# Carrying the last three tiles' down projection and half of the token chain over the joint between passes

## The chip, the cores and the metric

The kernel runs on one core of a Trainium2 chip. The metric is the device time of one execution in microseconds; beside the timed runs there is one profiled execution. Differences are told against the median of three timed runs.

## What is computed

Four samples (B = 4) go through one block each, in three parts:

```python
h = tok(x, W)                      # patches of 16 with stride 8, real FFT, linear map to 64
...
h = concatenate([h, txt], axis=1)
h = h + attn(layernorm(h), ...)    # one head of 64, relative bias, softmax over all tokens
h = h + ffn(layernorm(h), ...)     # causal attention of 4 heads and 2 key heads with rope, then experts
...
# the experts of ffn, per token:
probs = softmax(flat @ router_w.T);  tp, ti = top_k(probs, 2);  tp = tp / (sum(tp) + 1e-9)
for e in range(8):
    hh = silu(flat @ w1[e].T) * (flat @ w3[e].T)
    out = out + weights[:, e:e + 1] * (hh @ w2[e].T)
```

A sample has 64 channels, 128 time steps and 64 variables, so 64 x 16 patches, that is 1024 tokens, and 32 tokens of text, 1056 in all. The hidden width of an expert is 170, so all eight have 1360 hidden rows.

## The kernel before, in words

Tokens are kept in tiles of 128 rows. There are nine tiles (NT), eight full ones and tile 8 with 32 rows. The 1360 hidden rows of the experts are cut into NC = 11 chunks of at most 128.

The work on a sample has steps with short names. **Token chain**: `tok` (patch products), `tokT` (transposition), `ln1a` to `ln1c` (the norms), then `turn1` (the normed tokens are transposed), `qkv1` (five products for the first attention), `split1` (query and key into a high and a low bf16 part), `stack1` (six groups of transpositions of those). The diff calls the first half TOK_HEAD and the second, from `turn1`, TOK_TAIL. **First attention** (S1, T1, E1, V1, X1, O1): scores, their maximum, exponentials, products with the values, output. `X_END` and `HEADS` are the norms behind it, the products of the second attention and rope. **Second attention** (S2, T2, E2, V2, X2, O2), causal, four heads, its query tiles in falling order from tile 8, the one with 32 rows. `Y_MID`: output projection, norm, router. `MOE`: the experts' first products, `up`, in three groups of three tiles and eleven chunks; while group t is computed, the second products (`down`) of group t-1 run between them. `MOE_END`: the down projection of the last three tiles, 6, 7 and 8, with nothing of `up` left to stand beside.

Samples overlap. `run_pass` (line 420) writes one pass for all engines: a block with one function per engine, each walking the same list of steps (`plan.order`) and issuing its own share of each. Behind each pass stand a clear of all semaphores and a barrier of all engines (lines 1490 to 1492). The order of steps is written by hand: `place(main, (side, places), ...)` (line 136) puts steps of one sample between steps of another at given positions. There are five lists (lines 211 to 215), run in this order (lines 1495 to 1500):

- ORDER_FIRST: the weights, and the token chain of sample 0.
- ORDER_START: first attention of sample 0, then X_END and HEADS with the token chain of sample 1 between them.
- ORDER_FULL, in a loop of two rounds (`nc.Fori(0, B - 2)`): second attention of one sample with the first attention of the next, begun five query tiles later (`A12`), Y_MID and `tok` of the sample after it in its last part, then MOE and MOE_END with X_END, HEADS and the token chain between.
- ORDER_LAST1: the same for sample 2, with no token work.
- ORDER_END: second attention, Y_MID, MOE and MOE_END of sample 3.

Each engine works its list in order. TensorE writes scores to two banks in turn (`score_bank`, line 591, waits for VectorE's reduction, line 1299), transposed scores to two others (`exp_bank`, line 597, waits for ScalarE's exponential, line 922), and all jobs of the chains to two more (`job`, line 475, waits for the engine that empties them). Bank 4 holds the second attention's output, bank 5 that of the first; `down_piece` (line 753) uses the same two for the down projection, one tile in each in turn. `gate_tile` (line 1444) on VectorE takes a finished tile out: product with the gates (line 1448), sum over the experts (line 1451), sum with the residual into `res` (line 1454). SyncE loads the next sample at the head of a pass (line 442), stores `res` of tiles 0 to 5 when six are there (line 465) and the rest when nine are there (lines 467 to 469). GpSimd makes the row maximum's bf16 parts and the powers for the norms.

Of the kernel before, what the change touches and what calls it, by code (L numbers as in the profile page):

```python
# [154 lines left out]
MOE_END = [[("down", m) for m in range(a, a + 3)] for a in range(0, 3 * NC, 3)]  # L155
WEIGHTS = [[("wv", 0), ("wa", 0)], [("wt", 0), ("wt", 1)], [("wt", 2), ("wt", 3)], [("w2blocks", 0)], [("rel", 0)] + [("relq", k) for k in range(3)],
# [56 lines left out]
ORDER_FULL = A12_TOK + place(MOE + MOE_END, (X_END + HEADS, X_AT), (TOK_HEAD + TOK_TAIL, NEXT_AT))  # L213
ORDER_LAST1 = A12_END + place(MOE + MOE_END, (X_END + HEADS, X_AT))
ORDER_END = A2 + Y_MID + MOE + MOE_END


class Plan:
# [5 lines left out]
    def __init__(self, order):  # L224
# [25 lines left out]
        self.scores, self.exps = ns, nk  # L250

# [12 lines left out]
def program(nc, A, out):  # L264
    ctx = ExitStack()
    with ctx:
# [126 lines left out]
        s_txt, s_xload = sem("s_txt"), sem("s_xload")  # L393
# [26 lines left out]
        def run_pass(plan, by, b_tok):  # L420
# [3 lines left out]
            is_first, is_last = "fold" in plan.names, "ln2a" not in plan.names  # L424
# [9 lines left out]
            with nc.Block() as block:  # L434
                @block.sync
                def _(sp):
                    if is_first:
                        wv = A["tok_w"].rearrange("o (f c) -> f o c", c=C)
                        sp.dma_start(dft[:, :], A["dft"]).then_inc(s_w, 16)
                        sp.dma_start(w_raw[:, :, :], wv).then_inc(s_w, 16)  # L440
                    if has_tok:
# [22 lines left out]
                    if has_y:  # L464
                        sp.wait_ge(s_res, 6)
                        sp.dma_start(out[by][0:6 * P, :].rearrange("(i p) c -> p i c", p=P), res[:, 0:6, :]).then_inc(s_out, 16)
                        sp.wait_ge(s_res, NT)
                        sp.dma_start(out[by][6 * P:FULL * P, :].rearrange("(i p) c -> p i c", p=P), res[:, 6:FULL, :]).then_inc(s_out, 16)
                        sp.dma_start(out[by][FULL * P:, :], res[0:REST, FULL, :]).then_inc(s_out, 16)
                        if is_last:  # L470
                            sp.wait_ge(s_out, 48)

                @block.tensor
                def _(pe):
# [72 lines left out]
                    def turn(name, hl, s_hl, n):  # L547

                        pe.wait_ge(s_hl, n)
# [203 lines left out]
                    def down_piece(t, m):  # L753


                        i, (c, e0, ne, blk) = CHUNK_TILES * t + m // NC, W2B[m % NC]
                        w, dst, r = tokens(i), bank[4 + i % 2], rows_of(c)
                        if m == 0:
                            pe.wait_ge(s_u, (t + 1) * NC)
                        if c == 0:  # L760
                            if i >= 2:
                                pe.wait_ge(s_res, i - 1)
# [11 lines left out]
                        "router": router, "up": up, "down": lambda m: down_piece(2, m),  # L774
                        "turn1": lambda _: turn("turn1", hl_x, s_hl_x, plan.count("ln1c", SPLIT_X)),
# [786 lines left out]
```

## Time and profile before

| | us |
|---|---|
| timed runs, lowest / median / highest of 3 | 895.61 / 895.94 / 900.25 |
| profiled execution | 900.84 |
| its span, first to last instruction | 899.1 |

The mean granted clock of TensorE in the profiled execution is 0.866 of full. In rows of the trace, a line with a start, a duration and an engine is one instruction or a run of the same ones (xN); in brackets stands how long that engine was idle before it and what ended that. PE is TensorE, PEld its weight load, DVE VectorE, ACT ScalarE, POOL GpSimd and SPq SyncE's queue.

### The profile page before, as it was taken

Reading aid. Unit: us, or ns where it says so; the run is one execution under the profiler, and the core shown is the slowest. Engines: PE = TensorE matmul, PEld = TensorE weight load, DVE = VectorE, ACT = ScalarE, POOL = GpSimd, SP = SyncE. Lnnn points to the kernel's source line nnn. Section 1 sums busy time; section 2 is a strip of 40 time slices with the busy share of each in tenths; the row PEclk is TensorE's granted clock in tenths of the full one; section 3 lists DMA queues with packets and bytes.
Section 4 is the critical chain, followed back from the end, with each engine's and each line's share of the span. In section 5 each row is a group of like instructions: output and inputs, shape, how many; then the busy total and the mean of one; then the engine's idle time right before and its main releaser. Section 6 shows DMA issues by size and latency. Waiting matters only on the chain. (4 is left out here: it accounts for less than half of the span.)

```text
span 899.1 us, 17762 instructions
## 1 busy us (share of the span) xinstructions
PE 677.9 (75%) x6975; PEld 473.8 (53%) x6991; DVE 515.6 (57%) x1240; ACT 350.6 (39%) x823; POOL 137.4 (15%) x251
## 2 busy tenths in 40 slices
PE   6647972587997588587997688687997587875596
PEld 6325641345665376345665377445665375453276
DVE  0553435475544768475544768665545877753566
ACT  0223323535633345345532434345643351454331
POOL 4130025000103231000112231000113310001100
PEclk9957995579999889879997788869997899798699
DMA  9405000050000000320000000000000000000000
GB/s 174 85 0 96 2 1 1 3 94 1 2 1 1 1 1 1 66 45 1 2 1 1 1 1 1 13 2 2 1 3 1 1 1 13 1 1 2 1 1 13
DMA packets 23848, 14.40 MB, mean 16 GB/s; under 512 B 14426, under 2 KB 23642, under 8 KB 23770
## 3 DMA queue, kind: packets, MB, share of 16 engines
q1 hardware_dynamic: 16426, 10.86, 6.6%
q10 hardware_dynamic: 7344, 2.42, 1.7%
q8 instruction: 59, 0.97, 0.5%
q14 instruction: 19, 0.16, 0.1%
HBM read 12.19 MB, written 1.09 MB: 15 GB/s over the span
## 5 line engine op out<-in xcount | busy, mean ns | idle before, releaser
L1299 DVE TENSOR_REDUCE pmax<-bank 128x1 f32<-128x512 f32 (+14 forms) x288 | 152.4, 537 | 121.7 <-PE bank L674 56.4
L922 ACT ACTIVATE pt<-bank 128x512 f32<-128x512 f32 (+4 forms) x328 | 141.2, 462 | 114.8 <-PE bank L640 39.5
L746 PE MATMUL bank<-ht_m,wt_hi 128*128 128x384 bf16 (+3 forms) x264 | 90.4, 349 | 38.4 <-DVE hid L1461 38.1
L764 PE MATMUL bank<-w2s,hid 128*128 128x128 f32 (+4 forms) x792 | 107.0, 280 | 4.5 <-DVE hid L1461 4.4
L764 PEld LDWEIGHTS bank<-w2s,hid 128*128 128x128 f32 (+2 forms) x792 | 102.6, 192 | 11.0 <-DVE hid L1461 5.9
L963 ACT ACTIVATE silu<-bank 128x384 f32<-128x384 f32 (+2 forms) x132 | 60.8, 463 | 113.7 <-PE bank L747 112.9
L671 PE MATMUL bank<-fk,fq 128*32 128x352 bf16 (+6 forms) x232 | 87.5, 382 | 22.6 <-PEq L1492 10.5
L1461 DVE TENSOR_TENSOR hid<-bank,silu 128x384 f32<-128x384 f32 (+2 forms) x132 | 67.1, 520 | 45.7 <-ACT silu L963 44.7
L747 PE MATMUL bank<-ht_m,wt_lo 128*128 128x384 bf16 (+3 forms) x264 | 89.3, 345 | 0.0
L692 PE MATMUL bank<-fqm,fk 128*128 128x128 bf16 (+1 forms) x720 | 69.8, 214 | 21.3 <-ACT pt L922 19.2
L692 PEld LDWEIGHTS bank<-fqm,fk 128*128 128x128 bf16 x720 | 44.4, 99 | 57.9 <-issue 47.0
L634 PE MATMUL bank<-qt,kt 128*128 128x128 bf16 (+1 forms) x324 | 62.5, 224 | 14.5 <-ACT qm L928 11.8
L746 PEld LDWEIGHTS bank<-ht_m,wt_hi 128*128 128x128 bf16 (+1 forms) x264 | 29.7, 112 | 62.2 <-DVE hid L1461 49.2
L1308 DVE CUSTOM_DVE_ANT_0 bank<-bank,relq 128x384 f32<-128x384 f32 (+6 forms) x60 | 33.3, 555 | 50.3 <-PE bank L611 49.9
L635 PE MATMUL bank<-qm,kt 128*128 128x128 bf16 (+1 forms) x324 | 62.0, 222 | 0.0
L1041 POOL TENSOR_SCALAR fqb<-rmax 128x4 bf16<-128x4 f32 (+1 forms) x36 | 8.7, 241 | 325.7 <-DVE rmax L1328 325.7
L650 PE MATMUL bank<-pt,v 128*64 128x128 f32 (+3 forms) x648 | 56.5, 283 | 0.5 <-ACT pt L922 0.5
L708 PE MATMUL bank<-pt,vf 128*32 128x128 f32 (+2 forms) x1440 | 46.6, 265 | 8.4 <-ACT pt L922 8.0
L634 PEld LDWEIGHTS bank<-qt,kt 128*128 128x128 bf16 x324 | 33.7, 104 | 28.8 <-ACT qm L928 16.7
L671 PEld LDWEIGHTS bank<-fk,fq 128*128 128x128 bf16 (+1 forms) x240 | 24.0, 101 | 44.1 <-issue 25.6
L650 PEld LDWEIGHTS bank<-pt,v 128*64 128x64 f32 (+1 forms) x648 | 37.2, 141 | 16.6 <-issue 11.0
L708 PEld LDWEIGHTS bank<-pt,vf 128*32 128x32 f32 (+1 forms) x1440 | 33.6, 113 | 15.7 <-issue 13.4
(241 smaller groups left out, 1246.9 us busy)
## 6 DMA issues: line engine op xcount, KB each, us to landing
xs<-in_x SPq DMA_DIRECT2D x8, 1024.0 KB, 11.0
hid<-in_w ACTq DMA_DIRECT2D x4, 320.0 KB
out_dram<-res SPq DMA_DIRECT2D x4, 192.0 KB, 2.3
pt<-bias_ext SPq DMA_DIRECT2D x1, 576.0 KB, 7.4
pt<-in_w ACTq DMA_DIRECT2D x1, 340.0 KB, 12.5
hid<-in_tok_w SPq DMA_DIRECT2D x1, 288.0 KB
out_dram<-res SPq DMA_DIRECT2D x4, 64.0 KB, 1.7
const<-in_const ACTq DMA_DIRECT2D x1, 244.5 KB, 3.1
```

What stands on the lines that cost most here:

```text
L634: nc.tensor.matmul(o, kt1[:, P * j:P * j + kw], qt[:, q0:q0 + w], start=True, stop=False)
L635: last = nc.tensor.matmul(o, kt2[:, P * j:P * j + kw], qm[:, q0:q0 + w], start=False, stop=(j > i))
L650: last = nc.tensor.matmul(bank[5][r0:r0 + C, 0:w], v1[0:kw, j, :], pt[0:kw, g % PT_RING, w * jj:w * jj + w], start=(j < 2), stop=(j >= NT ...
L671: last = nc.tensor.matmul(dst[0:w, 0:k1 - k0], fq[:, h // 2, q0:q0 + w], fk[:, h % 2, k0:k1], start=True, stop=not diag)
L692: last = nc.tensor.matmul(o, fk[:, h % 2, P * j:P * j + kw], fqm[:, h // 2, q0:q0 + w], start=True, stop=(j < i))
L708: last = nc.tensor.matmul(bank[4][32 * h:32 * h + 32, 0:w], vf[0:kw, j, h % 2, :], pt[0:kw, g % PT_RING, w * jj:w * jj + w], start=(j == 0 ...
L746: nc.tensor.matmul(dst, wt(wt_hi, first + c, r), ht_m[:, a:z], start=True, stop=False)
L747: last = nc.tensor.matmul(dst, wt(wt_lo, first + c, r), ht_m[:, a:z], start=False, stop=True)
L764: last = nc.tensor.matmul(dst[0:w, C * e0:C * (e0 + ne)], hid[0:r, t % 2, c, q0:q0 + w], w2s[0:r, C * blk:C * (blk + ne)], start=(c == 0), ...
L922: nc.scalar.activation(pt[0:kw, g % PT_RING, 0:m * w], bank[2 + g % 2][0:kw, 0:m * w], ACT.Exp, scale=scale_).then_inc(s_exp, 1)
L1299: nc.vector.tensor_reduce(parts[:, n:n + 1], bank[g % 2][0:w, 0:cols[1] - cols[0]], AX.X, ALU.max).then_inc(s_red, 1)
L1461: nc.vector.tensor_tensor(hid[0:r, t % 2, c, 0:z - a], bank[2 * pair(n) + 1][0:r, 0:z - a], silu[0:r, n % 3, 0:z - a], ALU.mult).then_inc( ...
```

## The change

The last three tiles' down projection (`LATE`) leaves the end of a pass and stands in the next pass, among the first 17 steps of the second attention: eleven groups of three pieces at LATE_AT. TOK_TAIL also leaves the end of its pass and stands among steps 26 to 84 of the next pass's second attention, at TAIL_AT. Only the last pass keeps MOE_END. The other side lists get new positions. The loop is gone: its two rounds are two passes of their own, since the first has no late tiles. In the starting pass TOK_TAIL is taken off the end as well.

Waits follow: `res` counts the late tiles first (`plan.late`, 3 or 0); V1 of tile 0 waits for two late gates and V2 of its first tile for all three, since they share banks 4 and 5 with the late products; the store of tiles 6 to 8 stands at the head of the next pass on SyncE, ahead of the load of the next sample. The memset of two rows of `qm` no longer waits for the exponentials of its own pass and now signals `s_clear`, on which the first S1 waits.

```diff
+LATE = [[("late", m) for m in range(a, a + 3)] for a in range(0, 3 * NC, 3)]
...
+LATE_AT = [0, 0, 1, 2, 4, 5, 6, 8, 9, 10, 12]
+TAIL_AT = [26, 36, 46, 58, 70, 84]
 MID_AT = [2, 6, 14, 18, 24, 30, 36]
 TOK_AT = [0, 16, 30]
-X_AT = [0, 3, 6, 8, 10, 13, 14, 16, 18, 20, 23, 26, 29]
-NEXT_AT = [19, 21, 25, 28, 30, 32, 32, 35, 39, 43]
+X_AT = [0, 2, 5, 7, 9, 12, 14, 16, 19, 22, 25, 28, 31]
+HEAD_AT = [17, 20, 23, 26]
 WEIGHTS_AT = [0, 2, 3, 4, 4, 5, 6, 8, 9, 10]
-START_AT = [0, 2, 5, 7, 9, 10, 12, 13, 13, 13, 13, 13, 13]
-A12_END = A12[:LAST_A2] + place(A12[LAST_A2:], (Y_MID, MID_AT))
-A12_TOK = A12[:LAST_A2] + place(A12[LAST_A2:], (Y_MID, MID_AT), (TOK_X, TOK_AT))
+START_AT = [0, 2, 5, 7, 9, 10, 12]
+SECOND, FIRST_LEFT = A12[:LAST_A2], A12[LAST_A2:]
+EXPERTS = place(MOE, (X_END + HEADS, X_AT))
...
-ORDER_START = A1 + place(X_END + HEADS, (TOK_X + TOK_HEAD + TOK_TAIL, START_AT))
-ORDER_FULL = A12_TOK + place(MOE + MOE_END, (X_END + HEADS, X_AT), (TOK_HEAD + TOK_TAIL, NEXT_AT))
-ORDER_LAST1 = A12_END + place(MOE + MOE_END, (X_END + HEADS, X_AT))
-ORDER_END = A2 + Y_MID + MOE + MOE_END
+ORDER_START = A1 + place(X_END + HEADS, (TOK_X + TOK_HEAD, START_AT))
+ORDER_FULL0 = (place(SECOND, (TOK_TAIL, TAIL_AT)) + place(FIRST_LEFT, (Y_MID, MID_AT), (TOK_X, TOK_AT))
+               + place(MOE, (X_END + HEADS, X_AT), (TOK_HEAD, HEAD_AT)))
+ORDER_FULL1 = (place(SECOND, (LATE, LATE_AT), (TOK_TAIL, TAIL_AT)) + place(FIRST_LEFT, (Y_MID, MID_AT), (TOK_X, TOK_AT))
+               + place(MOE, (X_END + HEADS, X_AT), (TOK_HEAD, HEAD_AT)))
+ORDER_LAST1 = place(SECOND, (LATE, LATE_AT), (TOK_TAIL, TAIL_AT)) + place(FIRST_LEFT, (Y_MID, MID_AT)) + EXPERTS
+ORDER_END = place(A2, (LATE, LATE_AT)) + Y_MID + MOE + MOE_END
...
+                    def store_rest(b, n):
+                        sp.wait_ge(s_res, n)
+                        sp.dma_start(out[b][6 * P:FULL * P, :].rearrange("(i p) c -> p i c", p=P), res[:, 6:FULL, :]).then_inc(s_out, 16)
+                        sp.dma_start(out[b][FULL * P:, :], res[0:REST, FULL, :]).then_inc(s_out, 16)
+
+                    if by_late is not None:
+                        store_rest(by_late, plan.late)
                     if has_tok:
                         load_x(sp, b_tok, s_xload)
...
                     if has_y:
-                        sp.wait_ge(s_res, 6)
+                        sp.wait_ge(s_res, plan.late + 6)
...
                         if i == n == 0 and plan.before("stack1", "S1"):
+                            pe.wait_ge(s_clear, 1)
                             for k in range(6):
                                 taken(pe, "stack1", k)
...
+                        if i == n == 0 and plan.late:
+                            pe.wait_ge(s_res, 2)
...
+                        if PLACE[i] == n == 0 and plan.late:
+                            pe.wait_ge(s_res, plan.late)
...
+                    def late_piece(m):
+                        if m == 2 * NC:
+                            pe.wait_ge(s_res, 1)
+                        down_product(2, m)
...
-                        if k == 0 and "E1" in plan.names:
-                            dve.wait_ge(s_st, plan.exps)
-                            nc.vector.memset(qm[C:C + 2, :], 0.0)
+                        if k == 0 and not is_first:
+                            nc.vector.memset(qm[C:C + 2, :], 0.0).then_inc(s_clear, 1)
...
-        run_pass(Plan(ORDER_FIRST), None, 0)
-        run_pass(Plan(ORDER_START), None, 1)
-        with nc.Fori(0, B - 2) as b:
-            run_pass(Plan(ORDER_FULL), b, b + 2)
-        run_pass(Plan(ORDER_LAST1), B - 2, None)
-        run_pass(Plan(ORDER_END), B - 1, None)
+        run_pass(Plan(ORDER_FIRST), None, 0, None)
+        run_pass(Plan(ORDER_START), None, 1, None)
+        run_pass(Plan(ORDER_FULL0), 0, 2, None)
+        run_pass(Plan(ORDER_FULL1), 1, 3, 0)
+        run_pass(Plan(ORDER_LAST1), 2, None, 1)
+        run_pass(Plan(ORDER_END), 3, None, 2)
```

## Rows read from the trace of the kernel before

**Rows 1.** The page: the span, and the loads of the samples.

```profile
span 899.1 us, 17762 instructions
...
xs<-in_x SPq DMA_DIRECT2D x8, 1024.0 KB, 11.0
```

**Rows 2.** Windows: stretch, length, busy PE PEld DVE ACT POOL, PEclk, DMA, GB/s.

```profile
378.78:386.91 8.13, 5.86 (x17) 1.54 (x17) 6.05 (x13) 0.00 (x0) 0.45 (x2) 0.50 1.13 190
386.91:394.32 7.41, 7.04 (x129) 3.87 (x130) 5.88 (x10) 2.64 (x10) 0.47 (x2) 0.71 0.06 11
...
402.38:426.00 23.62, 18.63 (x282) 12.27 (x282) 14.23 (x35) 12.78 (x32) 1.79 (x8) 1.00 0.01 1
...
768.74:777.30 8.56, 8.23 (x129) 4.29 (x131) 6.09 (x10) 3.78 (x11) 0.47 (x2) 0.52 0.01 2
...
162.00:176.70 14.70, 8.34 (x54) 5.39 (x54) 5.39 (x11) 8.00 (x15) 0.00 (x0) 0.50 0.00 1
```

**Rows 3.** Timeline: end of the loop's first round, head of its second.

```profile
361.16 0.44 SPq L466 DMA_DIRECT2D out_dram<-res  x1
...
372.95 0.33 SPq L469 DMA_DIRECT2D out_dram<-res  x1
...
378.78 0.47 PE L671 MATMUL bank<-fk,fq 128*32 128x352 bf16 x1 [8.58 <-issue]
```

**Rows 4.** Timeline: end of the loop's second round, head of the pass behind it.

```profile
567.65 0.40 SPq L466 DMA_DIRECT2D out_dram<-res  x1
...
579.41 0.33 SPq L469 DMA_DIRECT2D out_dram<-res  x1
581.17 0.12 PEld L671 LDWEIGHTS bank<-fk,fq 128*32 128x32 bf16 x2 [4.66 <-issue]
```

**Rows 5.** Timeline: end of the pass ORDER_LAST1, head of the last.

```profile
751.24 0.38 SPq L466 DMA_DIRECT2D out_dram<-res  x1
...
759.01 0.47 SPq L469 DMA_DIRECT2D out_dram<-res  x1
760.64 0.74 PE L671 MATMUL bank<-fk,fq 128*32 128x352 bf16 x2 [4.08 <-PEq L1492]
```

**Rows 6.** Timeline: end of the pass ORDER_START, head of the loop.

```profile
161.16 1.78 DVE L1291 COPY fk<-bank 64x640 bf16<-64x640 bf16 x4
...
175.59 1.09 ACT L883 COPY kt<-bank 66x640 bf16<-66x640 bf16 x2 [0.35 <-PE bank L576]
...
178.00 0.45 PE L671 MATMUL bank<-fk,fq 128*32 128x352 bf16 x1 [1.96 <-PEq L1492]
```

**Rows 7.** Timeline: turn1 and qkv1 between the experts' products, first round.

```profile
351.44 0.38 PEld L554 LDWEIGHTS bank<-identb,hl_x 128*128 128x128 bf16 x5
...
352.44 0.30 PE L746 MATMUL bank<-ht_m,wt_hi 128*128 128x288 bf16 x1
...
354.61 0.10 PEld L567 LDWEIGHTS bank<-wa_hi,ht_x 128*128 128x128 bf16 x1
...
357.44 0.32 PE L746 MATMUL bank<-ht_m,wt_hi 128*80 128x288 bf16 x1
```

**Rows 8.** Timeline and groups by line: down products, gate steps, reductions of tile 8.

```profile
749.34 7.22 PE L764 MATMUL bank<-w2s,hid 128*128 128x64 f32 x66 [0.37 <-DVE hid L1461]
...
856.51 1.49 PE L764 MATMUL bank<-w2s,hid 128*128 128x128 f32 x6
...
762.34 5.53 DVE L1299 TENSOR_REDUCE pmax<-bank 32x1 f32<-32x352 f32 x10 [0.27 <-PE bank L674]
...
L1451 DVE TENSOR_REDUCE gsum<-gated 128x64 f32<-128x512 f32 (+1 forms) x36 | 37.2, 1035 | 1.2
...
L1448 DVE TENSOR_TENSOR gated<-bank,gate_w 128x512 f32<-128x512 f32 (+1 forms) x36 | 24.5, 681 | 9.3 <-PE bank L764 9.1
...
L1454 DVE TENSOR_TENSOR res<-gsum,base 128x64 f32<-128x64 f32 (+1 forms) x36 | 8.1, 224 | 1.2
```

**Rows 9.** Timeline: exponentials of tile 7 in the loop's second round.

```profile
395.50 4.92 ACT L922 ACTIVATE pt<-bank 128x512 f32<-128x512 f32 x8 [0.49 <-PE bank L692]
```

More of the change, by code:

```diff
@@ L250, in __init__ @@
         self.scores, self.exps = ns, nk
+        self.late = CHUNK_TILES if "late" in self.names else 0
     def before(self, a, b):
@@ L390, in nat_rows @@
             return {W_QKV2: P, W_WO: C, W_ROUTER: NE}.get(k) or rows_of((k - W_ONE) % NC)
[L393 removed]
+        s_txt, s_xload, s_clear = sem("s_txt"), sem("s_xload"), sem("s_clear")
         s_dve, s_pool = sem("s_dve"), sem("s_pool")
@@ L418, in chunk_cols, with run_pass @@
             return t * CW, min((t + 1) * CW, TOK)
-        def run_pass(plan, by, b_tok):
+        def run_pass(plan, by, b_tok, by_late):
             has_tok, has_y, has_end = "tok" in plan.names, "up" in plan.names, "ln2a" in plan.names
-            is_first, is_last = "fold" in plan.names, "ln2a" not in plan.names
+            is_first, is_last = "fold" in plan.names, "down" in plan.names
             def taken(eng, name, k):
@@ L464, in _ @@
                     if has_y:
-                        sp.wait_ge(s_res, 6)
+                        sp.wait_ge(s_res, plan.late + 6)
                         sp.dma_start(out[by][0:6 * P, :].rearrange("(i p) c -> p i c", p=P), res[:, 0:6, :]).then_inc(s_out, 16)
[L467 to L471, printed above, removed]
+                    if is_last:
+                        store_rest(by, plan.late + NT)
+                        sp.wait_ge(s_out, 48)
                 @block.tensor
@@ L753, in down_piece, with down_product @@
                     def down_piece(t, m):
+                        i, c = CHUNK_TILES * t + m // NC, W2B[m % NC][0]
+                        if m == 0:
+                            pe.wait_ge(s_u, (t + 1) * NC)
+                        if c == 0 and i >= 2:
+                            pe.wait_ge(s_res, plan.late + i - 1)
+                        down_product(t, m)
+                    def late_piece(m):
+                        if m == 2 * NC:
+                            pe.wait_ge(s_res, 1)
+                        down_product(2, m)
+                    def down_product(t, m):
                         i, (c, e0, ne, blk) = CHUNK_TILES * t + m // NC, W2B[m % NC]
                         w, dst, r = tokens(i), bank[4 + i % 2], rows_of(c)
[L758 to L762, printed above, removed]
                         q0 = P * (i % CHUNK_TILES)
@@ L773, in _ @@
                         "S2": S2, "T2": T2, "E2": E2, "V2": V2, "X2": X2,
-                        "router": router, "up": up, "down": lambda m: down_piece(2, m),
-                        "turn1": lambda _: turn("turn1", hl_x, s_hl_x, plan.count("ln1c", SPLIT_X)),
+                        "router": router, "up": up, "down": lambda m: down_piece(2, m), "late": late_piece,
+                        "turn1": lambda _: turn("turn1", hl_x, s_hl_x, 1 if plan.before("ln1c", "turn1") else 0),
                         "turn3": lambda _: turn("turn3", hl_y, s_hl_y, plan.count("ystart", SPLIT_Y)),
@@ L1451, in gate_tile @@
                         link(nc.vector.tensor_reduce(gsum[0:w, :], gated[0:w, :].rearrange("p (e c) -> p c e", c=C), AX.X, ALU.add))
-                        if i == 0:
+                        if n == plan.late + 1:
                             dve.wait_ge(s_base, 1)
@@ L1481, in _ @@
                         "ln3a": ln3a, "ln3b": ln3b, "ln3c": ln3c, "rope": rope_, "rmsa": rmsa, "rmsb": rmsb, "router": router,
-                        "up": up, "down": down,
+                        "up": up, "down": down, "late": late,
                         "wo": lambda k: from_project("wo", k, x1, xl),
```

18 lines of the change are left out of this document (12 added, 6 removed).

## The prediction

> **What bounds the kernel now.** I read the page first for the span and the size of the loads [rows 1], then busy time by stretch [rows 2], then the timeline at each of the four joints between passes that the change touches [rows 3 to 6], and last the operations that are moved [rows 7 to 9]. No engine bounds the whole. A pass is a chain of stages with a limit each, and the joints are where work runs out: all engines finish, SyncE issues its last stores, and TensorE starts again. The profiled execution took 900.84 us (span 899.1, [rows 1]); the median of the three timed runs is 895.94, 4.9 lower. The sum below is made against 900.84 and then moved down by those 4.9. A change under 0.5% (4.5 us) can hardly be told from none here.
>
> **What comes off the ends.** After the change a pass that is not the last ends when the gate work of tile 5 and the store of tiles 0 to 5 are out. The three tiles 6 to 8 and the second half of the token chain (turn1, qkv1, split1, stack1) come after the joint.
>
> Second loop round into the pass behind it: the first store is issued until 567.65 + 0.40 = 568.05, the last one until 579.41 + 0.33 = 579.74, TensorE starts at 581.17 [rows 4]. So the joint itself takes 1.4 us from SyncE's last issue, and 11.7 us between the two stores go. The same in the first round: 361.60 to 373.28, also 11.7 [rows 3]. In the pass without token work: 751.62 to 759.48, 7.9 [rows 5]. The two full passes also lose turn1 (351.44 to 352.44) and qkv1 (354.61 to 357.44) from between the experts' products, 3.8 us that TensorE, in order, spent on nothing else [rows 7]. The starting pass ends with turn1 to stack1 all alone: from the end of the fk copies (162.94) to the last copy at 176.68, 13.7 us [rows 6]. Sum: 13.7 + 2 x (11.7 + 3.8) + 7.9 = 52.6 us.
>
> **The loop.** The way back to the loop's head costs more than the other joints: 378.78 - 373.28 = 5.5 us from the last store's issue to TensorE [rows 3], against 1.4 [rows 4], 760.64 - 759.48 = 1.2 [rows 5] and 178.00 - 176.68 = 1.3 [rows 6]. Written out, that is a joint like the others: 4.2 us go. TensorE sits in "issue" for all of that time while the other engines have begun, so I take it to be its instructions that are late. What would speak against it is the x load, issued at that moment too: if that kept TensorE waiting, nothing goes. But the load is issued in the same place at 178 us, where TensorE is not held [rows 6]. So 4.2, with 0 as the other end. The Trainium skill (Runtime: NRT & Kernel Launch, "Instruction fetch mechanics") says that a taken branch out of the fetched window must wait for a fetch by DMA, while straight code is fetched ahead; by it the whole 4.2 us goes, and if it did not hold the sum would be 4.2 us worse. All in all 56.8 us come off.
>
> **What the late tiles add (three times).** They stand among the scores of the first query tile of the second attention, tile 8, which has 32 rows. That stretch takes 8.1 us now: TensorE is busy 5.9 and VectorE 6.05 [rows 2], with VectorE's reductions back to back, ten in 5.53 us [rows 8]. Now it gets 66 records of the down projection, which take 7.2 us at the high clock (2.4 GHz, 0.109 us each), and at the low one (1.2 GHz) 1.49 for six against about 0.8, so some 14 us for all [rows 8]. VectorE gets three times 0.68 + 1.04 + 0.22, 5.9 us; the third falls in the wait for the row maximum, so about 4.5 count. By VectorE the stretch would be 5.2 us longer (4.5, and the first 0.7 of products ahead of any score). By TensorE at the low clock it would be 14 longer than the little slack of 2 allows: +12.
>
> Which clock? Each of the joints is followed by a stretch at 0.50 granted: 378.78 to 386.91 is all low, 386.91 to 394.32 is 0.71, and after the last joint 0.52 until 777.3 [rows 2]. TensorE's pause before it was 4 to 9 us [rows 3 to 5]. After the change it is still about 4 us, since only what lay between is taken out, so I expect the low clock again at the start. But now TensorE is busy from its first instruction, where it was busy 5.9 of 8.1. I take the return after about 8 us: half of 8 is 4 us lost on a full-clock need of 7.2 + some 2.5 for the scores + 1.5 for the way over POOL and the transposition, 15 us against 8.1, +7. The next tile then runs at the high clock, which is worth 1: it took 7.4 at 0.71 and 8.6 at 0.52 [rows 2]. So **+6 each, 18 in all**; ends 3.7 (by VectorE, less the 1.5 of the next tile) and 11 each. The wait of tile 8's products for tile 6's gate (one bank) and V1's and V2's waits for the gates fall long after they are met. On SyncE the x load now stands behind the wait for tile 8's gate, some 15 us later than now; it lands in 11 us [rows 1] and its first reader, the token product, stands behind the whole second attention (three stretches of [rows 2] and more), so it costs nothing while that lead is there; without it TensorE would wait for the landing.
>
> **What the token tail adds (three times).** In the starting pass, with nothing beside it, its window shows TensorE busy 8.34 (all at the low clock), VectorE 5.39 (0.9 of it the fk copies), ScalarE 8.00 us [rows 2]. It is put between the second and fifth query tile of the second attention. There TensorE is busy 18.6 of 23.6 us, VectorE 14.2, ScalarE 12.8 [rows 2], so 5 us of TensorE and 11 of ScalarE are free, though not when wanted: ScalarE runs eight exponentials without a gap in 4.92 us [rows 9] and rests while TensorE multiplies by the values. The exponentials' banks are two, so whatever stands between two exponentials on ScalarE stops TensorE soon. By place: turn1 lies beside VectorE-bound reductions of tile 7, about 0.5; qkv1's third job waits for VectorE to empty the first, 1.8 with the last two; split1 is one lump of some 2.5 us of copies, 2.2 of it on the path; stack1 has two places where the third job waits for ScalarE's copies of the first, 2.7 and 1.8. That is **9.0 each, 27 in all**. Lower end: half of the 8.34, 4.2, were only TensorE's own work at full clock to count; upper: 8.0 + 4.5 + about 5 with nothing overlapping, 17.5. The serial 13.7 us of the starting pass [rows 6] lies between; 9.0 is the middle of 4.2 and 13.7. VectorE's 4.5 us are hidden by its 40% of idle time there, and if that cover is gone the scores' banks come free late, which the upper end holds. The new memset of qm and the waits on s_clear and s_res cost nothing, as they are done 20 us before their reader.
>
> The heads' and the token chain's new places among the experts move nothing in number; I put them at 0, with 2 us either way.
>
> **Sum:** -56.8 + 18 + 27 = -11.8. Against 900.84 that is 889.0 for a profiled run; against the median **884 us**.
>
> **The rivals.**
> *The cover is better* (0.17): the clock comes back at once or does not fall, and the tail costs little more than TensorE's own work: 3 x 3.7 + 3 x 6 = 29, so -28 and 868 us. For it: VectorE and ScalarE have room in the second attention. Against: the last joint has the low clock after a pause of 4.1 us only [rows 2, 5].
> *The low clock lasts through the late tiles* (0.15): +11 each, -56.8 + 33 + 27 = +3, 899 us, no difference. For it: the low clock lasted 8.1 + 0.58 x 7.4 = 12.4 us after TensorE's restart in the second loop round (a mean of 0.71 is low for 58% of a stretch) and nearly all of 16.7 after the last joint [rows 2, 5]. Against: it was not busy in that time as it now would be.
> *The tail is serial* (0.13), the case on the slower side: place, ScalarE between two exponentials and TensorE in order behind it; price, 17.5 us each. -56.8 + 18 + 52.5 = +13.7, 910 us. It decides from 13 us each on, where the gain is gone; above 14.5 the kernel is slower by over 0.5%. For it: exponentials without a gap [rows 9]. Against: the free 5 and 11 us of [rows 2].
> *The joint does not shrink* (0.05): what held TensorE at 378.78 is not the branch, and the last experts, with less work between them, wait for VectorE, so the 3.8 in the full passes stays too: 4.2 + 7.6 less, -11.8 + 11.8 = 0, 896 us.
>
> **How the numbers follow.** The forecast has 0.50, with its own range from 877 to 891 (2 us per late group and per tail either way). The range of 8 in 10 is 872 to 900: it takes in the forecast, the upper part of the first rival, the second and the last, and leaves out the serial tail and the best cover's lower half. Faster by over 0.5%: 0.49 + 0.17 = 0.66; within: 0.01 + 0.15 + 0.03 = 0.19; slower: 0.13 + 0.02 = 0.15.
>
> **What the new profile would show.** From the store of tiles 0 to 5 to TensorE's first score or late product about 1.3 us at every joint, the former loop's among them; if 5 there, the loop step is wrong. First query tile about 14 to 15 us where 8.1 was, with the granted clock low for less than 10 us: at 20 us or more with all of it low, the second rival. Second attention with token tail about 9 us longer behind that; over 13 and the third holds. The starting pass 13.7 us shorter and the stretch of the experts in the full passes some 4 us shorter. The forecast as a whole is wrong if the late tiles and a tail together cost over 19 us per pass.

## The result, and the profile after

The changed kernel takes 905.45 us in the median of nine runs (903.48 to 909.09), the kernel before 896.62 in nine (894.96 to 901.13), a ratio of 1.0094 (95% interval 1.0072 to 1.0116). It is slower by 0.9%, where 884 us and a gain of 11.8 us were forecast.

The page of the changed kernel, its span and the costliest group that moved (busy us and mean ns of one after the count):

```profile
span 902.4 us, 17711 instructions
...
L792 PE MATMUL bank<-w2s,hid 128*128 128x128 f32 (+4 forms) x792 | 130.3, 313 | 12.0 <-PEq L1525 11.5
```

These are the same 792 records of the down projection as before, where the page had 107.0 us for them:

```profile
L764 PE MATMUL bank<-w2s,hid 128*128 128x128 f32 (+4 forms) x792 | 107.0, 280 | 4.5 <-DVE hid L1461 4.4
```

23 us more for the same products points to a lower clock, or to ends that are modelled otherwise, so the place to look at is where they now stand. The windows of the first query tile, from TensorE's restart behind a joint to the transposition of tile 8, in the three passes with late tiles (columns as in [rows 2]):

```profile
357.85:378.59 20.74, 19.78 (x83) 14.33 (x83) 10.37 (x21) 0.00 (x0) 0.45 (x2) 0.54 0.01 3
378.59:387.94 9.35, 8.35 (x136) 4.92 (x139) 7.03 (x12) 4.78 (x13) 0.46 (x2) 0.63 0.66 124
566.25:582.89 16.64, 14.17 (x82) 10.50 (x83) 10.29 (x21) 0.00 (x0) 0.45 (x2) 0.85 0.02 5
753.56:774.31 20.75, 19.86 (x83) 14.33 (x83) 10.37 (x21) 0.00 (x0) 0.45 (x2) 0.54 0.01 3
```

Where the stretch took 8.1 us with VectorE full [rows 2], it now takes 20.7, 16.6 and 20.8 us. In the first and the last TensorE is busy 95% of it at a granted clock of 0.54 of full, so nearly all of it at the lower of its two levels, 1.2 GHz; VectorE has 10.4 us of work in it. The middle one got its full clock back early (0.85) and is 4 us shorter. The query tile behind them has not become shorter either (second line: 9.35 us at 0.63). The same stretches, cut off where the clock came back:

```profile
357.85:376.60 18.75, 18.75 (x75) 13.77 (x75) 8.63 (x16) 0.00 (x0) 0.00 (x0) 0.50 0.01 3
566.25:571.30 5.05, 5.05 (x20) 4.16 (x20) 0.51 (x1) 0.00 (x0) 0.00 (x0) 0.50 0.05 13
```

So at the first joint TensorE works for 18.75 us without a gap that the profile shows, all of it at 0.50, and at the middle one for 5.05 us.

The joint itself did what was forecast. Timeline at the former loop head:

```profile
353.21 0.78 PE L792 MATMUL bank<-w2s,hid 128*128 128x64 f32 x6
...
355.98 0.22 DVE L1481 TENSOR_TENSOR res<-gsum,base 128x64 f32<-128x64 f32 x1
356.24 0.42 SPq L480 DMA_DIRECT2D out_dram<-res  x1
357.85 2.90 PE L792 MATMUL bank<-w2s,hid 128*128 128x64 f32 x12 [3.85 <-PEq L1525]
```

1.2 us from SyncE's last issue (356.66) to TensorE, where 5.5 were [rows 3], and 2.90 us for the first twelve late products, 0.24 each, against 0.109 at the high clock [rows 8].

The other two stages, from the first transposition of the second attention to the experts (three passes), and the experts in the two full passes:

```profile
171.87:291.18 119.31, 101.06 (x1305) 69.69 (x1311) 62.13 (x164) 57.98 (x144) 13.92 (x39) 0.93 0.04 8
378.59:499.71 121.12, 102.48 (x1306) 70.25 (x1311) 63.18 (x166) 59.26 (x145) 13.93 (x39) 0.92 0.11 20
582.89:692.17 109.28, 90.65 (x1282) 63.55 (x1287) 61.46 (x163) 57.83 (x143) 13.91 (x39) 0.96 0.01 2
291.18:352.97 61.79, 47.10 (x320) 35.79 (x319) 48.57 (x106) 25.62 (x54) 15.24 (x11) 0.83 0.00 1
499.71:561.40 61.69, 47.10 (x320) 35.96 (x319) 48.57 (x106) 25.56 (x54) 15.25 (x11) 0.83 0.00 1
```

Set against a second profile of the kernel before (f0_before_again below, profiled at 896.10 us, nearer to the median than the first one) the stages can be set side by side. Each number is the length in the changed kernel less that in the one before:

| stage | forecast, us | measured, us |
|---|---|---|
| all up to the second attention of sample 0, the starting pass's token tail gone | -13.7 | -15.0 (-13.8 at the tail, -1.2 ahead of it) |
| three joints, last `up` to restart (4.2 of it the loop) | -35.5 | -15.6 - 12.1 - 7.9 = -35.6 |
| experts, all passes | -7.6 | -0.1 - 0.2 - 0.3 - 0.9 = -1.5 |
| first query tile, three late groups | +21 | +12.6 + 8.5 + 12.7 = +33.8 |
| the query tile behind each of them | -3 | +0.9 + 0.3 + 0.9 = +2.0 |
| second attention behind those, four passes | +27 | +9.6 + 9.3 + 6.4 - 0.2 = +25.1 |
| sum | -11.8 | +8.8 |

What stands behind the last `up` of the last pass is 0.7 us shorter, so the two spans differ by 8.1 us. The late groups with the tile behind them are off by 18 us and the experts by 6; the other rows lie within 2 us of their price. The experiments ask why.

### The profile page after: what moved, and what is told of

Its sections match the earlier page's. It is cut to its first block and busy times, and to the rows that moved or that the text cites. A ratio compares the mean times of both kernels' runs of the same rounds, so it can differ in the third digit from the quotient of the medians.

```text
span 902.4 us, 17711 instructions
## 1 busy us (share of the span) xinstructions
PE 690.1 (76%) x6972; PEld 491.4 (54%) x6991; DVE 514.7 (57%) x1240; ACT 347.2 (38%) x822; POOL 137.3 (15%) x251
## 5 line engine op out<-in xcount | busy, mean ns | idle before, releaser
L792 PE MATMUL bank<-w2s,hid 128*128 128x128 f32 (+4 forms) x792 | 130.3, 313 | 12.0 <-PEq L1525 11.5
L792 PEld LDWEIGHTS bank<-w2s,hid 128*128 128x128 f32 (+2 forms) x792 | 119.1, 217 | 24.1 <-issue 17.4
L765 PE MATMUL bank<-ht_m,wt_lo 128*128 128x384 bf16 (+3 forms) x264 | 91.3, 352 | 0.0
L687 PE MATMUL bank<-fk,fq 128*32 128x352 bf16 (+6 forms) x229 | 85.2, 378 | 6.4 <-DVE pmax L1326 3.6
L648 PE MATMUL bank<-qt,kt 128*128 128x128 bf16 (+1 forms) x324 | 61.9, 222 | 15.0 <-ACT qm L956 12.3
L764 PEld LDWEIGHTS bank<-ht_m,wt_hi 128*128 128x128 bf16 (+1 forms) x264 | 30.8, 117 | 61.4 <-DVE hid L1488 47.8
L961 ACT COPY fqm<-bank 128x256 bf16<-128x256 bf16 (+1 forms) x36 | 12.8, 354 | 85.2 <-PE bank L698 83.8
## 6 DMA issues: line engine op xcount, KB each, us to landing
pt<-in_w ACTq DMA_DIRECT2D x1, 340.0 KB, 12.5
```

Source lines behind the costliest of these rows:

```text
L648: nc.tensor.matmul(o, kt1[:, P * j:P * j + kw], qt[:, q0:q0 + w], start=True, stop=False)
L687: last = nc.tensor.matmul(dst[0:w, 0:k1 - k0], fq[:, h // 2, q0:q0 + w], fk[:, h % 2, k0:k1], start=True, stop=not diag)
L764: nc.tensor.matmul(dst, wt(wt_hi, first + c, r), ht_m[:, a:z], start=True, stop=False)
L765: last = nc.tensor.matmul(dst, wt(wt_lo, first + c, r), ht_m[:, a:z], start=False, stop=True)
L792: last = nc.tensor.matmul(dst[0:w, C * e0:C * (e0 + ne)], hid[0:r, t % 2, c, q0:q0 + w], w2s[0:r, C * blk:C * (blk + ne)], start=(c == 0), ...
```

## The experiments

The timed runs of one kernel lie 2 to 10 us apart, so small differences are read from stages in the profiles and not from medians. A stage of the same instructions varies too: the second attention of the first full pass takes 119.3 to 122.0 us in the eight profiles that have the token tail in it, at a granted clock of 0.91 to 0.93, so a single stage that differs by under 3 us settles little. Ratios are to the kernel before on the same chip.

**The ladder: loop, then tail, then late tiles.** First, the kernel before with only the loop written out:

```diff
-        with nc.Fori(0, B - 2) as b:
-            run_pass(Plan(ORDER_FULL), b, b + 2)
+        run_pass(Plan(ORDER_FULL), 0, 2)
+        run_pass(Plan(ORDER_FULL), 1, 3)
```

> The kernel before with its loop's two rounds written out as two passes, nothing else moved. The profile of the changed kernel has 1.2 us from SyncE's last issue to TensorE's start at the former loop head, where 5.5 were. Theory A (the loop's way back costs what the joint showed): 4 us faster than before, ratio 0.995 to 0.996, and the joint at 1.2 to 1.4 us. Theory B (the 5.5 us belong to the x load or to this one execution): 0 to 1 us faster, ratio 0.999 to 1.001, the joint still at 5 or at 1.3 in both.

893.04 us, ratio 0.9954 (0.9929 to 0.9979): 4.3 us faster than the kernel before beside it (897.38). Timeline of this kernel at the former loop head:

```profile
374.48 0.47 SPq L469 DMA_DIRECT2D out_dram<-res  x1
376.06 0.55 SPq L374 DMA_DIRECT2D xs<-in_x  x1
376.08 0.13 PEld L671 LDWEIGHTS bank<-fk,fq 128*32 128x32 bf16 x2 [4.24 <-issue]
```

1.1 us from SyncE's last issue (374.95) to TensorE, and the x load is issued at the same moment and holds nothing up. Theory A holds: it was the way back and not the load. The pages count the packets of the queue that brings instructions, first the kernel before, then this one:

```profile
q8 instruction: 59, 0.97, 0.5%
q8 instruction: 57, 0.93, 0.4%
```

One packet of 16 KB on that queue starts at 376.22 in the kernel before, in the wait at the loop's head, lands after 0.92 us, and TensorE starts 1.6 us later; with the loop written out none starts in the joint. That agrees with the rule cited in the prediction (the Trainium skill, Runtime: NRT & Kernel Launch, "Instruction fetch mechanics"): a taken branch out of the fetched window waits for a fetch. Which engine the packet was for, the trace does not say.

Whether the wait belongs to every execution was asked of the kernel before itself, run again unchanged:

> The kernel before, unchanged, for a second profile of it. Its timed runs lie anywhere from 894 to 901 us, and the profile shown was at 900.8. Theory A (the wait at the loop's head is there in every execution): 5.5 us again from SyncE's last issue to TensorE at the loop's head, ratio 1.000. Theory B (it was a mark of that execution): about 1.3 us there, and a span of some 893 us.

897.79 us, ratio 1.0006 (0.9981 to 1.0032). Timeline of it at the loop head:

```profile
373.79 0.33 SPq L469 DMA_DIRECT2D out_dram<-res  x1
...
379.04 0.12 PEld L671 LDWEIGHTS bank<-fk,fq 128*32 128x32 bf16 x2 [8.16 <-issue]
```

4.9 us from issue to TensorE, and a packet of the instruction queue between them (376.48), again: Theory A. The 4.8 us by which this profile's span is shorter than the first one's are not there but in the second full pass (its experts took 61.9 us instead of 65.1, and the stretch from the second attention to them 110.9 instead of 112.2).

Next, the changed kernel with MOE_END left at the end of its own pass, so that only the token tail crosses:

```diff
-ORDER_FULL0 = (... + place(MOE, (X_END + HEADS, X_AT), (TOK_HEAD, HEAD_AT)))
+ORDER_FULL = (place(SECOND, (TOK_TAIL, TAIL_AT)) + place(FIRST_LEFT, (Y_MID, MID_AT), (TOK_X, TOK_AT))
+              + place(MOE + MOE_END, (X_END + HEADS, X_AT), (TOK_HEAD, HEAD_AT)))
...
-ORDER_END = place(A2, (LATE, LATE_AT)) + Y_MID + MOE + MOE_END
+ORDER_END = A2 + Y_MID + MOE + MOE_END
```

> The changed kernel with the down projection of tiles 6 to 8 left at the end of its own pass; the token chain's second half still crosses and the passes stay written out. Theory A (the late tiles are what the change lost by, 12.6, 8.5 and some 12 us in the first query tile and 1 to 2 in the next, against 7 to 9 us that they took at the end of a pass): 10 to 16 us faster than the changed kernel, about 890 to 895, ratio to the kernel before 0.993 to 0.998. Theory B (the token half in the second attention is what lost, 9.5, 11 and 6.4 us a pass against 13.7 in the starting pass but little in the full ones, where it stood between down products): within 4 us of the changed kernel, ratio 1.005 or more.

898.53 us, ratio 1.0009 (0.9989 to 1.0028): 6.9 us below the changed kernel, less than the 10 to 16 of Theory A and more than the 4 of Theory B, and 5.5 us above the written-out kernel. Both theories have a part. The same stages as above, of e1_written_out:

```profile
186.24:296.09 109.85, 95.57 (x1256) 64.50 (x1257) 57.90 (x156) 50.53 (x129) 13.93 (x39) 0.95 0.05 8
384.21:498.05 113.84, 99.35 (x1257) 66.71 (x1257) 58.27 (x156) 51.78 (x130) 13.91 (x39) 0.90 0.05 8
584.43:686.62 102.19, 88.45 (x1233) 60.33 (x1233) 56.65 (x153) 50.63 (x128) 13.90 (x39) 0.93 0.01 2
```

and of e2_tail_only:

```profile
172.26:292.07 119.81, 102.27 (x1310) 69.72 (x1310) 62.03 (x164) 58.01 (x144) 13.98 (x39) 0.93 0.04 8
374.52:494.00 119.48, 101.94 (x1310) 69.30 (x1311) 62.20 (x164) 59.08 (x145) 13.97 (x39) 0.93 0.05 8
576.36:689.08 112.72, 96.11 (x1286) 66.84 (x1287) 60.67 (x161) 58.11 (x143) 13.96 (x39) 0.89 0.01 2
```

The tail costs 10.0, 5.6 and 10.5 us there, 26 in all; TensorE's busy time grows by 6.7, 2.6 and 7.7 and ScalarE's by 7.3 to 7.5 each. The parts hold some clock as well: where 5.6 came the granted clock rose from 0.90 to 0.93, where 10.5 came it fell from 0.93 to 0.89. What it gave at the end of a pass is 14.0 us in the starting pass (restart at 164.17 against 178.15) but only 3.9 us in each full pass: from the last `up` to the restart e1_written_out has 16.6 us (359.51 to 376.11) and e2_tail_only 12.7 (353.83 to 366.56). There the tail had stood between down products that took the time anyway. So crossing costs 26 and gives 22 of it back. That is a loss of 4 us; the medians show 5.5, the two profiled spans 2.0 (895.1 against 893.1), with the experts 2.4 us shorter.

From e2_tail_only to the changed kernel, the last `up` to the transposition of tile 8 goes from 12.7 + 8.0 = 20.7 us to 4.9 + 20.7 = 25.6 at the first and last such joint, and to 21.5 at the middle one: 10.5 us lost in all, of which 6.9 show in the medians.

**Is it the clock?** TensorE is given 12 products that nobody reads at the end of the three passes in front of a late group, into a bank of the jobs once it has been emptied:

```diff
+                    if has_y and has_end:
+                        k = len(plan.job)
+                        pe.wait_ge(s_taken[k % 2], k // 2)
+                        for _ in range(12):
+                            nc.tensor.matmul(bank[6 + k % 2][:, :], wt_hi[:, 0:P], rel_hi[:, 0:512], start=True, stop=True)
```

> The changed kernel with 12 products of 128x512 bf16 that nobody reads, issued by TensorE at the end of the three passes in front of a late group, so that it is busy until the barrier, some 2.6 us of its 3.9 us pause. Theory A (the late tiles cost that much because they run at the granted clock of 0.5, and that comes from the pause): the clock stays at 1.0 behind these joints, the first query tile takes 13 to 14 us instead of 20.7 and 16.6, and the kernel is 12 to 20 us faster than the changed one. Theory B (the clock falls for another reason, or not the clock but VectorE bounds the stretch): the stretch stays above 16 us and the time within 3 us of the changed kernel's, or a little above it.

891.19 us, ratio 0.9927 (0.9902 to 0.9952), 14 us faster than the changed kernel, and faster than the kernel before. Timeline of it at the same joint:

```profile
354.22 2.75 PE L821 MATMUL bank<-rel_hi,wt_hi 128*128 128x512 bf16 x12
...
358.26 1.58 PE L792 MATMUL bank<-w2s,hid 128*128 128x64 f32 x12 [1.28 <-PEq L1530]
```

and its windows of the first query tile in the three passes, and of the next tile once:

```profile
358.26:372.62 14.36, 11.88 (x83) 8.65 (x83) 10.30 (x21) 0.00 (x0) 0.45 (x2) 1.00 0.02 5
372.62:382.55 9.93, 9.52 (x139) 5.17 (x140) 7.30 (x12) 4.84 (x13) 0.47 (x2) 0.55 0.75 143
559.89:574.25 14.36, 11.88 (x82) 8.66 (x83) 10.29 (x21) 0.00 (x0) 0.45 (x2) 1.00 0.02 6
746.35:760.71 14.36, 11.88 (x83) 8.66 (x83) 10.30 (x21) 0.00 (x0) 0.45 (x2) 1.00 0.02 5
```

With TensorE at rest for 1.28 us instead of 3.85 the clock stays at 1.00 through all three stretches, and each takes 14.36 us, 0.4 above what was expected. Nothing else was changed, so Theory A holds: the low clock, brought on by the rest before, is worth 6.4, 2.3 and 6.4 us, 15.1 in all. It comes down on the query tile behind them (0.55). The Trainium skill (TensorE: Matmul & The Clock Gate, "Part 1: The HAM clock gate") says that the throttled state is the default and activity releases it. The filled kernel agrees with that, 1.00 for the products that had 0.54; the changed one agrees only in part, as 18.75 us of work without a gap stood at 0.50 before the release came.

Even at the full clock the stretch is 6.2 us longer than the 8.1 us without late products. The 66 records alone (length, busy PE and PEld, PEclk, DMA, GB/s), here and in the changed kernel:

```profile
358.26:372.62 14.36, 9.20 (x66) 7.35 (x66) 1.00 0.02 5
357.85:378.59 20.74, 15.80 (x66) 12.71 (x66) 0.54 0.01 3
```

They keep TensorE busy for 9.2 us between scores, where 7.2 were read from a stretch of them back to back [rows 8]. With the scores TensorE is busy for 11.9 us and waits for 2.5, mostly for VectorE's reductions (1.5) and for GpSimd ahead of the transposition (0.9).

Against the written-out kernel with nothing moved (893.04) the filled one is 1.9 us faster, which the intervals of the two (0.9902 to 0.9952 and 0.9929 to 0.9979) do not tell from none. So the change itself gives next to nothing even at the full clock; most of what the filled kernel gains over the one before is the loop's 4.3 us.

The same with 5 products instead of 12:

> The changed kernel with 5 products that nobody reads in place of the 12 of e3_filled_pause, some 1.1 us of the 3.9 us pause, so TensorE still rests 2.7 us in front of a late group. Theory A (what decides is the rest before the joint, and the products themselves do nothing else): the first query tile lies between the two, at 20.7 behind some joints and 14.4 behind others, time between 891 and 905 us. Theory B (any work at the end of the pass keeps the clock): 14.4 us behind all three, the time of e3_filled_pause.

909.92 us, ratio 1.0132 (1.0084 to 1.0181). Windows of the first query tile in the three passes:

```profile
361.71:377.62 15.91, 13.43 (x83) 9.96 (x83) 10.30 (x21) 0.00 (x0) 0.45 (x2) 0.89 0.02 5
565.31:584.57 19.26, 18.83 (x83) 13.37 (x83) 10.12 (x20) 0.00 (x0) 0.45 (x2) 0.56 0.02 4
758.90:779.64 20.74, 20.13 (x83) 14.53 (x83) 10.30 (x20) 0.00 (x0) 0.45 (x2) 0.52 0.01 3
```

TensorE rested 2.7 to 2.8 us here (the restart at 758.90 shows 2.72), and the clock fell behind one joint late and behind two at once: Theory A in the stretches, so work at the end of a pass does not keep the clock by itself. The total is above the 905 us that were expected, though the three stretches together are 2 us shorter than in the changed kernel. Of the 5.9 us by which its span is longer than the changed kernel's (908.3 against 902.4), 3.9 lie ahead of the first of these products, where both kernels have the same instructions, and 3.8 in the second attention of the last pass but one (113.0 against 109.3, clock 0.91 against 0.96). Why is open.

Does filling help without any late tiles? The kernel before, written out, with the same 12 products:

> The kernel before with its loop written out (e1_written_out) and the same 12 products that nobody reads at the end of the three passes that end with experts. No work crosses a joint. Theory A (the low clock behind a joint comes from the pause, and what it costs is set by the TensorE work standing there): the clock stays high for longer behind these joints, the first query tile stays at 8.1 us since VectorE bounds it, the next shortens from 8.3 to about 6.5, so 1 to 2 us a joint and 3 to 6 us in all, 887 to 890 us, ratio to the kernel before 0.989 to 0.992. Theory B (the gain of e3_filled_pause is not the late group's): 10 us or more faster than e1_written_out, as there.

892.49 us, ratio 0.9957 (0.9935 to 0.9979), 0.6 us below e1_written_out. Windows of the first query tile, the next one, and the first tile at the other two joints:

```profile
373.71:381.32 7.61, 4.89 (x16) 1.43 (x17) 6.04 (x13) 0.00 (x0) 0.45 (x2) 0.72 0.93 175
381.32:389.15 7.83, 7.61 (x128) 3.86 (x130) 5.97 (x10) 3.79 (x11) 0.47 (x2) 0.62 0.64 105
572.86:580.65 7.79, 5.17 (x17) 1.47 (x17) 6.05 (x13) 0.00 (x0) 0.45 (x2) 0.64 0.00 0
752.43:760.03 7.60, 4.89 (x16) 1.43 (x17) 6.02 (x13) 0.00 (x0) 0.45 (x2) 0.73 0.01 2
```

0.4 to 1.0 us a joint over both tiles, against e1_written_out, and not the 3 to 6 in all of Theory A: behind the joint TensorE has little to do beside VectorE's 6.0 us of reductions, so the clock, though fuller (0.64 to 0.73, against 0.50 in [rows 2]), drops within the stretch and is worth little. Theory B (10 us or more) is out, so the 14 us by which e3_filled_pause beats the changed kernel are the late groups' and what follows them.

**Is it VectorE?** The changed kernel without the gate work of the late tiles (of tiles 6 to 8 of the first three samples only one sum of 64 columns is left):

```diff
                     def late(m):
                         if (m + 1) % NC == 0:
-                            gate_tile(CHUNK_TILES * 2 + m // NC, m // NC + 1)
+                            ...
+                            nc.vector.tensor_tensor(res[0:w, i, :], bank[4 + i % 2][0:w, 0:C], base[0:w, i, :], ALU.add).then_inc(s_res, 1)
```

> The changed kernel with the gate work of the late tiles left out on VectorE: no product with the gates and no sum over the experts for tiles 6 to 8 of the first three samples, only one sum of 64 columns to res, so 1.7 of 1.95 us a tile go. Theory A (behind the joint TensorE at the low clock bounds the first query tile): the stretch shortens by 0 to 3 us from 20.7, 16.6 and 20.8, and the kernel is 2 to 8 us faster than the changed one. Theory B (VectorE with 10 us of work and the turns between the two bounds it): each stretch loses 4.5 to 5 us, the kernel 13 us or more.

899.42 us, ratio 1.0045 (1.0023 to 1.0066). Windows of the first query tile:

```profile
357.35:378.09 20.74, 19.77 (x82) 14.31 (x83) 6.61 (x16) 0.00 (x0) 0.45 (x2) 0.54 0.01 3
565.77:580.53 14.76, 13.74 (x82) 10.52 (x83) 6.55 (x16) 0.00 (x0) 0.45 (x2) 0.83 0.02 6
753.00:773.74 20.74, 19.87 (x82) 14.32 (x83) 6.61 (x16) 0.00 (x0) 0.45 (x2) 0.54 0.01 3
```

3.8 us of VectorE's work are gone, and the stretch is as long as before to a hundredth where the clock is low: TensorE alone bounds it there. Where the clock came back early, 1.9 us go. The median is 6.0 us below the changed kernel's, more than these stretches show. The profiled run, 904.01 us, is one of four of the twelve at 904; the other eight took 897.6 to 901.7 us, with a mean granted clock of 0.863 to 0.869 where the four have 0.856 to 0.858. None of the eight was profiled, so where they had their clock back is not known. And at the high clock throughout:

> e3_filled_pause with the gate work of the late tiles left out as in f3_late_no_gates. With the low clock that left the first query tile at 20.7 us to a hundredth, so TensorE bounded it. Here the clock is high and the stretch is 14.4 us. Theory A (TensorE in order with its waits for VectorE's reductions still bounds it: 7.2 us of products, some 3 of scores, the rest turns between the two): 13 to 14.4 us. Theory B (VectorE's 10 us of reductions and gates bound it at the high clock): 10 to 11.5 us, and the kernel 9 to 12 us faster than e3_filled_pause.

886.49 us, ratio 0.9877 (0.9831 to 0.9923). Windows at two of the joints:

```profile
357.40:369.89 12.49, 11.46 (x82) 8.66 (x83) 6.54 (x16) 0.00 (x0) 0.45 (x2) 1.00 0.02 6
555.81:568.29 12.48, 11.46 (x82) 8.65 (x82) 6.54 (x16) 0.00 (x0) 0.45 (x2) 1.00 0.03 7
```

12.5 us, between the two theories: 1.9 us go with the gates, and 12.5 stay with TensorE and its turns with VectorE. So at the high clock both engines hold the stretch a little, and its own floor is some 4 us above the 8.1 us without late tiles.

**Is there a better place?** The changed kernel with the late products spread over six query tiles, all three tiles through bank 5:

```diff
-LATE = [[("late", m) for m in range(a, a + 3)] for a in range(0, 3 * NC, 3)]
+LATE = [[("late", NC * i + m) for m in range(a, min(a + 3, NC))] for i in range(3) for a in range(0, NC, 3)]
-LATE_AT = [0, 0, 1, 2, 4, 5, 6, 8, 9, 10, 12]
+LATE_AT = [3, 8, 31, 35, 39, 43, 49, 53, 61, 65, 73, 79]
...
-                        if m == 2 * NC:
-                            pe.wait_ge(s_res, 1)
-                        down_product(2, m)
+                        if m >= NC and m % NC == 0:
+                            pe.wait_ge(s_res, m // NC)
+                        down_product(2, m, bank[5])
```

> The changed kernel with the late products spread over the first six query tiles of the second attention (places 3 to 79 instead of 0 to 12), all three tiles through bank 5 instead of 4 and 5, so that most of them run behind the stretch of low clock and beside ScalarE's exponentials. Theory A (their price is the clock and the lack of cover in the first query tile): the first query tile is back at 10 to 11 us, a late group costs 6 to 8 us altogether instead of 14, and the kernel is 15 to 24 us faster than the changed one, ratio to the kernel before 0.983 to 0.993. Theory B (TensorE in order has no free time anywhere in the second attention, so that the 7 us of products and their waits cost the same wherever they stand): at most 5 us faster than the changed kernel.

901.63 us, ratio 1.0047 (1.0030 to 1.0064), 3.8 us below the changed kernel. Windows of the first query tile of one pass, and of the stretch from there to the experts in all three:

```profile
360.70:371.68 10.98, 8.40 (x28) 4.14 (x29) 5.97 (x13) 0.00 (x0) 0.45 (x2) 0.53 0.02 6
371.68:498.12 126.44, 108.66 (x1364) 75.83 (x1365) 67.86 (x173) 59.05 (x145) 13.98 (x39) 0.93 0.10 19
575.76:692.53 116.77, 100.48 (x1340) 71.65 (x1340) 66.17 (x170) 57.98 (x143) 13.96 (x39) 0.92 0.01 2
764.27:843.76 79.49, 56.50 (x791) 38.77 (x792) 41.19 (x91) 34.62 (x82) 8.24 (x19) 0.82 0.01 2
```

The first tile gets 9.8, 5.5 and 9.8 us back, and 5.3, 7.5 and 7.7 go again behind it, although ten of the twelve groups now stand mostly at the high clock (0.82 to 0.93). These ten keep TensorE busy for 7.9 to 8.0 us a pass, so what is put between the exponentials costs two thirds of its own busy time or nearly all of it. Theory B, in the total and nearly so in the stretches: little of TensorE's idle time in the second attention is for the taking. One bank for all three tiles has a small part in it: TensorE waits 1.2 us in the last pass for VectorE to empty it, and the profile shows no such wait in the other two.

**The experts.** The filled kernel with the old places of the other steps:

```diff
-X_AT = [0, 2, 5, 7, 9, 12, 14, 16, 19, 22, 25, 28, 31]
-HEAD_AT = [17, 20, 23, 26]
+X_AT = [0, 3, 6, 8, 10, 13, 14, 16, 18, 20, 23, 26, 29]
+HEAD_AT = [19, 21, 25, 28]
```

> e3_filled_pause with the places of the heads and of the token chain's first half among the experts set back to those of the kernel before (X_AT and the first four of NEXT_AT). The stretch of the experts in the full passes is 61.7 us long in every version, with turn1 and qkv1 in it or without. Theory A (the 3.8 us that they took on TensorE went to the new places of the other steps): the stretch is 58 us in both full passes, 7 us faster than e3_filled_pause in all. Theory B (they stood in time that VectorE's chain left anyway, and what bounds the stretch is VectorE with the waits for it): the stretch stays within 1 us of 61.7 and the time within 2 us.

891.83 us, ratio 0.993 (0.9899 to 0.9961); in the medians no different from e3_filled_pause, though its runs spread from 885.13 to 894.73. Windows of the experts in the two full passes:

```profile
290.85:350.97 60.12, 45.28 (x319) 33.98 (x319) 48.22 (x106) 25.62 (x54) 15.17 (x11) 0.86 0.00 1
489.47:548.52 59.05, 43.35 (x319) 32.50 (x319) 48.29 (x106) 25.61 (x54) 15.17 (x11) 0.92 0.00 1
```

60.1 and 59.1 where the new places give 61.8 and 61.7. The granted clock differs, 0.86 and 0.92 against 0.83, and that has to be taken out first. The same stretch of the second full pass in the kernel before, with turn1 and qkv1 in it, in its second profile and in its first:

```profile
498.09:559.96 61.87, 46.27 (x347) 34.48 (x347) 50.57 (x111) 26.76 (x56) 15.18 (x11) 0.92 0.00 1
499.09:564.20 65.11, 50.27 (x347) 37.63 (x347) 50.72 (x111) 26.98 (x56) 15.18 (x11) 0.83 0.00 1
```

The same instructions take 61.9 us at 0.92 and 65.1 at 0.83. At equal clock, then, leaving turn1 and qkv1 out gives 2.8 us with the old places (59.1 against 61.9 at 0.92) and 3.3 with the new ones (61.8 against 65.1 at 0.83), near the forecast 3.8. What took it back goes with the clock. With the new places the stretch takes 61.4 to 61.9 us at 0.83 to 0.87 in all fourteen passes profiled; with the old ones six of ten have 0.92. So the step is mostly Theory A, in the stretch: the new places come with the lower clock. By what they bring it is not shown, nor what the stretch would take with them at 0.92, which no profile has; and that the old ones shorten the kernel is not shown either.

## Why the prediction was wrong

- **The ends** (-13.7 and three joints): right. The tail of the starting pass gave 13.8 us, and the joints came within 0.5 us each.
- **The loop** (4.2): right, by e1_written_out and its joint.
- **The late tiles, +6 each**: the step that failed. 35.8 us were measured in place of 18, with the tile behind each group. Three terms of it were too small. The need at the full clock was put at 11.2 us (7.2 of products, 2.5 of scores, 1.5 behind them); e3_filled_pause, with the clock at 1.00 throughout, takes 14.4, so 9.5 us are missing over three groups. The low clock was put at 4 us lost each, with the return after about 8 us. It came back 18.8, 5.0 and some 19 us after the restart and cost 6.4, 2.3 and 6.4, which is 3 us more in all. The tile behind was to give 1 us back each time and took 0.9, 0.3 and 0.9 more, at 0.63 in the pass shown: 5 us. "I take the return after about 8 us" had no row behind it; the rows that were there had the low clock for 12.4 us and for nearly all of 16.7.
- **The experts' 3.8 in each full pass**: 0.1 and 0.2 us came. The price itself was near, 2.8 to 3.3 us at equal clock. The term that failed, as far as the runs show, is the new places put at 0: with them the stretch runs at 0.83, where it mostly had 0.92. That is 6 us of the miss.
- **The low clock lasts** (the second rival, 0.15) is the case that came at two joints of three. Its +12 for the stretch is what was measured there (12.6 and 12.7). It had got 0.15 on the argument that TensorE would be busy from the start. It was, and the clock stayed low even so. That its 899 us and the experts' 6 make the measured 905 is in part luck, as the middle joint was cheaper than its price and the tiles behind dearer.
- **The tail, +9 each**: 25 us against 27. With parts from 6.4 to 9.6 here, and 5.6 to 10.5 in e2_tail_only, 9.0 as a middle of two bounds was also well met by luck. The serial tail of the third rival is out. What the prediction did not put side by side is that in a full pass only 3.9 us stood against these 9: that is the tail's marginal time beside the down products, which e2_tail_only shows.
- **The best cover** (0.17) did not come, and its price was too low as well: with the clock held through the stretch, in e3_filled_pause, a late group cost 6.2 us there, where it had 5.2 less 1.5 for the tile behind, and the time was 891 where it had 868.

The sign that the forecast had set for itself, late tiles and a tail over 19 us in one pass, came in the second full pass: 12.6 + 10.2 us. The range ended at 900 because the low clock and the experts' step were each taken alone. Both missing together was no case in it.

## What to carry to other kernels

Price moved TensorE work at the clock of the place it goes to. Behind a barrier at which TensorE rests some 4 us that is the low one, for as long as rows of such joints show it. Price it also among what stands there: the late products took 9.2 us between scores and 7.2 back to back, at the same clock. A dozen products that nobody reads, put into the rest, were worth 14 us here, where 9 us of products stood right behind it, and under 1 us where nothing did (f1_before_filled). Compare a stage before and after at equal granted clock, or a gain is hidden by it, as the experts' was.

A block that stands beside other work at the end of a stage gives back only its marginal time when it is taken out, so measure that and not its length, and take idle time of an in-order engine as cover only where the wait at that very place is seen. Measure each part of a change by itself: of this one only the written-out loop was a gain.

## What the runs showed of the hardware

The clock of the group behind a joint went with the rest in front of it: 1.28 us of rest in e3_filled_pause, 1.00 granted for 14.4 us at three joints of three; 2.7 to 2.8 us, 0.89, 0.56 and 0.52; 3.8 us, 0.54, 0.85 and 0.54. Once low, the clock stayed low through 18.75 us in which the profile shows TensorE busy without a gap, which I had not expected. Why it came back early at one joint and not at its neighbours, behind the same rest and with the same products behind it, is open.
